# Last layer of a four-layer graph network: eleven dense tiles, scores from three bf16 rows, a third of the copies on VectorE

## What was changed

In layer 3 tile 9 joins the dense tiles, so that there are 11 dense tiles (88 chunks) and 21 sparse ones with 150 slots, and the plan of that layer is laid out for 2.15 us a step in place of 2.7. Layers 1 and 2 keep ten. One mask more is gathered, made and stored in the prelude, after tiles 4 and 10 in place of after tile 6.

The first dense tile of layer 3 still makes its scores with the f32 product. The ten others use a bf16 product with three rows: the key numbers `h @ a2` are read with the rows (column D of the table), transposed by TensorE at step 6, split by VectorE into three bf16 parts that add up to them, stored to DRAM and loaded back as three rows of 4096; a left side of ones adds the three.

In layer 3 VectorE copies every third chunk of transposed probabilities from PSUM to SBUF; ScalarE copies the others. `hs_rows` becomes one column wider.

```diff
 HEAD = 9
+HEAD3 = 10
...
-        self.dense = list(range(HEAD)) + [LAST]
-        self.sparse = [t for t in range(HEAD, tiles) if t != LAST]
+        self.dense = list(range(head)) + [LAST]
+        self.sparse = [t for t in range(head, tiles) if t != LAST]
...
-    plan = Plan(T, 2.7)
+    plans = {1: Plan(T, HEAD, 2.7), 2: Plan(T, HEAD, 2.7), 3: Plan(T, HEAD3, 2.15)}
...
-        hs_rows = sb("hs_rows", [P, T, D])
+        hs_rows = sb("hs_rows", [P, T, D + 1])
...
+        f2_dram = nc.dram_tensor("f2_rows", (3, N), BF16).ap()
+        f2_rows = landing[0:3, N // 2:N].bitcast(BF16)
+        f2_parts = landing[0:T, 3 * P * 4:27 * P // 2].bitcast(BF16).rearrange("t (c p) -> t c p", c=3)
+        f2_rest = landing[0:T, 27 * P // 2:29 * P // 2].bitcast(F32)
+        f2_ones = landing[0:3, 29 * P // 2:15 * P].bitcast(BF16)
...
+        def copied(layer, g):
+            if layer == 3 and g % 3 == 2:
+                return pT_moved, g // 3 + 1
+            return pT_copied2, chunks_before(layer) + g + 1 - ((g + 1) // 3 if layer == 3 else 0)
...
@@ SyncE
+                for m in range(EXTRA):
+                    sp.wait_ge(mask_made, 2 * (m + 1))
+                    sp.dma_start(mask_rows[mask_tile(m)], masks[m % 2]).then_inc(mask_stored[m % 2], 16)
...
+                        columns = W3R if layer == 3 else D
...
+                    if layer == 3:
+                        sp.wait_ge(f2_split, 1)
+                        sp.dma_start(f2_dram.rearrange("c (t p) -> t c p", p=P), f2_parts).then_inc(f2_stored, 16)
+                        sp.wait_ge(f2_stored, 16)
+                        sp.dma_start(f2_rows, f2_dram).then_inc(f2_in, 16)
...
@@ GpSimd, prelude
-                    if t == 0:
-                        gather_mask(0)
-                    if t == 9:
-                        gather_mask(1)
+                    if t in (0, 7, 13):
+                        gather_mask((0, 7, 13).index(t))
...
@@ TensorE
+                        if g == 8 and layer == 3:
+                            pe.wait_ge(f2_ones_ready, 1)
+                            pe.wait_ge(f2_in, 16)
...
-                        pe.matmul(bank, lhs, part, start=True, stop=False)
+                        if layer == 2 or n == 0:
+                            pe.matmul(bank, qT[n] if layer == 2 else w_a2[:, :], part, start=True, stop=False)
+                        else:
+                            pe.matmul(bank, f2_ones, f2_rows[:, c * 512:(c + 1) * 512], start=True, stop=False)
...
-                            pe.wait_ge(pT_copied2, first + g - 1)
+                            pe.wait_ge(*copied(layer, g - 2))
...
-                        pe.wait_ge(pT_copied2, first + g + 1)
+                        pe.wait_ge(*copied(layer, g))
...
+                        if layer == 3 and g == 6:
+                            pe.wait_ge(rowT_copied, rowT_issued)
+                            pe.transpose(ps_t[0:T, 0:P], hs_rows[:, :, D], ident[:, :]).then_inc(f2T_ready, 1)
...
@@ ScalarE
-                    if t == 6:
-                        make_mask(0)
-
-                make_mask(1)
+                    if t in (4, 10):
+                        make_mask((4, 10).index(t))
+
+                make_mask(EXTRA + 1)
...
-                        if 0 <= g - 11 < CHUNKS:
+                        if 0 <= g - 11 < plan.chunks and copied(layer, g - 11)[0] is pT_copied2:
                             copy_probs(g - 11)
...
@@ VectorE
+                    def move_probs(g):
+                        dve.wait_ge(pT_ready2, first + g + 1)
+                        dve.wait_ge(pv_done2, first + g - 1)
+                        dve.tensor_copy(pT[:, g % 2, :], ps_big[:, 2 + g % 2, :]).then_inc(pT_moved, 1)
...
+                        if layer == 3 and g == 6:
+                            dve.wait_ge(f2T_ready, 1)
+                            step(dve.tensor_copy(f2_parts[:, 0, :], ps_t[0:T, 0:P]))
+                            step(dve.tensor_tensor(f2_rest, ps_t[0:T, 0:P], f2_parts[:, 0, :], ALU.subtract))
+                            step(dve.tensor_copy(f2_parts[:, 1, :], f2_rest))
+                            dve.tensor_tensor(f2_parts[:, 2, :], f2_rest, f2_parts[:, 1, :], ALU.subtract).then_inc(f2_split, 1)
...
+                        if 0 <= g - 11 < plan.chunks and copied(layer, g - 11)[0] is pT_moved:
+                            move_probs(g - 11)
```

More of the change, by code:

```diff
@@ L247, in build @@
         W3R = D + 1
-        ND, NS = len(plan.dense), len(plan.sparse)
-        CHUNKS, GROUPS = plan.chunks, (T - LONGER) // 4
-        WIDE = plan.slots[plan.sparse[0]]
+        ND, GROUPS = len(plans[1].dense), (T - LONGER) // 4
+        EXTRA = HEAD3 - HEAD
+        WIDE = plans[1].slots[plans[1].sparse[0]]
         flat = adj_groups[:, :, :, :].rearrange("p b g w -> p (b g w)")
@@ L296, in build @@
         tables = [nc.dram_tensor(f"table{layer}", (N + 1, widths[layer]), F32).ap() for layer in range(LAYERS)]
-        mask_rows = [nc.dram_tensor(f"mask{n}", (P, N), BF16).ap() for n in range(ND)]
+        mask_rows = {t: nc.dram_tensor(f"mask{t}", (P, N), BF16).ap() for t in plans[3].dense}
+        f2_dram = nc.dram_tensor("f2_rows", (3, N), BF16).ap()
[3 more added lines that the diff above has]
+        f2_ones = landing[0:3, 29 * P // 2:15 * P].bitcast(BF16)
         sorted_rows = nc.dram_tensor("sorted_rows", (N, W_X + 2 * D), U32).ap()
@@ L398, in build @@
         mask_in = [sem(f"mask_in{i}") for i in range(2)]
+        pT_moved = sem("pT_moved")
+        f2_ones_ready = sem("f2_ones_ready")
+        f2T_ready = sem("f2T_ready")
+        f2_split = sem("f2_split")
+        f2_stored = sem("f2_stored")
+        f2_in = sem("f2_in")
         final_ready = sem("final_ready")
@@ L425, in stores_before, with mask_tile @@
         def stores_before(n, b):
-            return len([m for m in range(n) if m % 2 == b and m != ND - 1])
+            return len([m for m in range(n) if m % 2 == b and m != EXTRA + ND - 1])
+        def mask_tile(m):
+            return HEAD + m if m < EXTRA else m - EXTRA if m < EXTRA + ND - 1 else LAST
         def mask_loads(layer, n):
@@ L435, in scatters_before, with dense_before, sparse_before, chunks_before @@
             return LONGER // 4 + T // 4 * (layer - 1)
+        def dense_before(layer):
+            return sum(len(plans[i].dense) for i in range(1, layer))
+        def sparse_before(layer):
+            return sum(len(plans[i].sparse) for i in range(1, layer))
+        def chunks_before(layer):
+            return sum(plans[i].chunks for i in range(1, layer))
+        def copied(layer, g):
+            if layer == 3 and g % 3 == 2:
+                return pT_moved, g // 3 + 1
+            return pT_copied2, chunks_before(layer) + g + 1 - ((g + 1) // 3 if layer == 3 else 0)
         def gathers_first(t):
-            return sum(plan.slots[i] - EARLY for i in range(t % 3, t + 1, 3))
+            return sum(plans[1].slots[i] - EARLY for i in range(t % 3, t + 1, 3))
         def gathers_done(layer, k):
             last = [i for i in range(LONGER) if i % 3 == k % 3][-1]
-            each = sum(plan.slots[plan.sparse[i]] for i in range(k % 3, NS, 3))
-            return gathers_first(last) + (layer - 1) * each + sum(plan.slots[plan.sparse[i]] for i in range(k % 3, k + 1, 3))
+            each = [[plans[i].slots[t] for t in plans[i].sparse] for i in range(1, layer + 1)]
+            return gathers_first(last) + sum(sum(e[k % 3::3]) for e in each[:-1]) + sum(each[-1][k % 3:k + 1:3])
         x_again = sem("x_again")
@@ L522, in sparse @@
                     else:
-                        sp.wait_ge(pv_done2, CHUNKS * (layer - 1))
+                        sp.wait_ge(pv_done2, first)
                     for b in range(4):
@@ L664, in gather_slots @@
                         if k >= 3:
-                            pool.wait_ge(gather_used, LONGER + NS * (layer - 1) + k - 2)
+                            pool.wait_ge(gather_used, LONGER + sparse_before(layer) + k - 2)
                         for s in range(plan.slots[t]):
@@ L684, in sparse @@
                     for g in range(-6, plan.steps):
-                        for k in range(NS):
+                        for k in range(len(plan.sparse)):
                             if g == (plan.start[k - 3] + 3 if k >= 3 else k - 6):
@@ L848, in sparse @@
                 for layer in range(1, LAYERS):
-                    first = CHUNKS * (layer - 1)
+                    plan, first = plans[layer], chunks_before(layer)
                     def transpose_group(c):
@@ L911, in transpose_u @@
                         pe.wait_ge(u_ready2, T * (layer - 1) + f + 1)
+                        if layer == 3 and f == 0:
+                            pe.wait_ge(f2_split, 1)
                         pe.wait_ge(rowT_copied, rowT_issued)
@@ L935, in delta_product @@
                             if plan.late(f):
-                                pe.wait_ge(s_used, CHUNKS)
+                                pe.wait_ge(s_used, plan.chunks)
```

(29 more changed lines are left out.)

75 lines of the change are left out of this document (38 added, 37 removed).

## The program it belongs to

```python
x = x + L0(relu(layernorm(x)), adj)          # maximum over the neighbours
x = x + L1(relu(layernorm(x)), adj, ...)     # softmax(q k^T, masked) v, two linear layers with relu
x = x + L2(relu(layernorm(x)), adj, ...)     # softmax(leaky_relu((x w0) x^T + b0), masked) x
hidden = relu(layernorm(x))
h = hidden @ W                               # layer 3
e = (h @ a1)[:, None] + (h @ a2)[None, :]    # one number per query row + one number per key column
e = where(e > 0, e, 0.2 * e)
e = where(adj > 0, e, -9e15)
out = x + elu(softmax(e, axis=1) @ h)
```

## Where the time went without the edit

| what | value |
|---|---|
| median of 3 runs | 1332.63 us (1327.61 to 1332.77) |
| profiled execution | 1325.7 us, span 1323.9 us |
| busy over the span: PE, DVE, ACT, POOL | 703.4, 941.5, 729.7, 912.2 us |
| layer 3, from its first gather to the end | 1075.3 to 1323.9 us |
| gathers in layers 1 to 3 | 480, 160 a layer |

### Profiler output for the unedited kernel

How to read it: one execution, slowest core, us unless ns; L and a number is a source line. 1 busy time by engine, 2 the same in 40 slices (tenths; PEclk the granted TensorE clock), 3 DMA queues, 4 the chain that set the end, 5 groups by cost and what they waited for, 6 DMA issues and landing times.

```text
span 1323.9 us, 15130 instructions
## 1 busy us (share of the span) xinstructions
PE 703.4 (53%) x4092; PEld 517.4 (39%) x4092; DVE 941.5 (71%) x2725; ACT 729.7 (55%) x1551; POOL 912.2 (69%) x964
## 2 busy tenths in 40 slices
PE   0000000000000034668899874899999759999985
PEld 0000000000000023346677673477776635767774
DVE  6999869887750632558799774888888637676764
ACT  6634343432030144438687764787887547677762
POOL 1777777777766773776677654777777557777776
PEclk9999999999999999989999985999999869999997
DMA  9988877873138621745556133333232344434321
GB/s 319 327 295 286 263 239 250 281 261 113 46 101 261 119 87 49 241 146 172 201 173 209 50 132 94 116 86 117 84 116 56 101 105 116 117 86 116 85 53 44
DMA packets 100816, 202.31 MB, mean 153 GB/s; under 512 B 17701, under 2 KB 47401, under 8 KB 95609
## 3 DMA queue, kind: packets, MB, share of 16 engines
q1 hardware_dynamic: 64760, 114.31, 25.1%
q0 software_dynamic: 31808, 84.90, 23.4%
q10 hardware_dynamic: 4160, 2.10, 0.5%
HBM read 174.48 MB, written 26.76 MB: 152 GB/s over the span
## 4 chain that ended last, share of the span: by engine, by line
POOL 28%; PE 20%; DVE 17%; issue 15%; DMA 11%; ACT 9%; POOLq 0%; ACTq 0%; SPq 0%; DVEq 0%
POOL adj_groups L668 13%; POOL work L607 7%; PE ps_acc L905 6%; DMA work<-table,early_slots 6%; PE ps_big L878 5%; DVE rows L1405 3%; PE ps_big L893 3%; DVE work L1707 3%; POOL sorted_rows L617 3%; POOL work L647 3%; ACT work L1160 2%; DMA adj_groups<-in_adj_dram,node 2%; POOL out_dram L636 2%; DVE work L1699 1%; DVE work L1673 1%
## 5 line engine op out<-in xcount | busy, mean ns | idle before, releaser
L668 POOL DMA_INDIRECT adj_groups<-table,rows x480 | 455.4, 949 | 164.7 <-issue 144.3
L607 POOL DMA_INDIRECT work<-table,early_slots x256 | 246.2, 962 | 112.8 <-issue 105.3
L905 PE MATMUL ps_acc<-hs_rows,pT 128*128 128x128 f32 x1920 | 265.4, 283 | 19.5 <-DVE u_s L1726 11.7
L905 PEld LDWEIGHTS ps_acc<-hs_rows,pT 128*128 128x128 f32 x1920 | 243.6, 199 | 21.9 <-issue 21.8
L1648 DVE CUSTOM_DVE_ANT_0 work<-ps_big,adj_groups 128x512 f32<-128x512 f32 x240 | 164.7, 687 | 95.8 <-ACT adj_groups L1153 74.1
L1055 ACT ACTIVATE hT<-adj_groups,minus_half 128x4096 bf16<-128x4096 int32 x32 | 118.7, 3708 | 161.9 <-DMA adj_groups<-in_adj_dram 161.8
L1168 ACT ACTIVATE pT<-ps_big 128x512 f32<-128x512 f32 x240 | 143.0, 596 | 107.1 <-PE ps_acc L905 102.9
L1366 DVE FIND_INDEX8 found_at<-ones,adj_groups 128x8 uint32<-128x520 int32 x256 | 177.0, 693 | 0.0
L893 PEld LDWEIGHTS ps_big<-ident,work 128*128 128x128 f32 x960 | 122.6, 145 | 106.3 <-ACT pT L1168 58.8
L725 PE MATMUL ps_big<-onehot_b,before_b 128*128 128x400 bf16 x2 | 0.8, 514 | 292.9 <-DVE onehot_b L1436 292.9
L893 PE MATMUL ps_big<-ident,work 128*128 128x128 f32 x960 | 148.5, 279 | 12.6 <-ACT pT L1168 12.6
(11 more groups left out here) (226 smaller groups left out, 1368.6 us busy)
## 6 DMA issues: line engine op xcount, KB each, us to landing
adj_groups<-in_adj_dram SPq DMA_DIRECT2D x32, 2048.0 KB, 9.5
adj_groups<-mask SPq DMA_DIRECT2D x20, 1024.0 KB, 4.9
mask<-adj_groups SPq DMA_DIRECT2D x10, 1024.0 KB, 4.1
adj_groups<-table,rows POOLq DMA_INDIRECT x480
hs_rows<-table SPq DMA_DIRECT2D x12, 512.0 KB, 6.5
work<-table,early_slots POOLq DMA_INDIRECT x256
rows<-sorted_rows SPq DMA_DIRECT2D x1, 2304.0 KB, 16.0
rows<-in_x_dram SPq DMA_DIRECT2D x4, 512.0 KB, 6.1
```

Of the source, the lines that this page charges most:

```text
L607: pool.indirect_dma_start(early_rows[:, b, k, :], None, tables[0], bass.IndirectOffsetOnAxis(ap=early_slots[:, b, k:k + 1], axis=0))\
L668: pool.indirect_dma_start(gathered[k % 3][:, s * width:(s + 1) * width], None, tables[layer], bass.IndirectOffsetOnAxis(ap=rows[:, t, s:s ...
L905: mm = pe.matmul(ps_acc[:, 0:D], pT[:, g % 2, b * P:(b + 1) * P], hs[:, j, :], start=(j == 0), stop=(j == T - 1))
```

## A guess before measuring

It took TensorE and GpSimd, both full in the last layer, as the bound, so both had to shorten. About 10 us gained there against 3.7 us for the mask: about -6 us from 1332.6 us, so 1326 us, between 1315 and 1336 us.

## On the chip

Slower: a run takes 1.3% more time than it did.

| what | before | after |
|---|---|---|
| median (lowest to highest) | 1330.39 us, 4 runs (1327.61 to 1332.77) | 1345.74 us, 4 runs (1345.61 to 1348.14) |
| profiled execution, its span | 1325.7, 1323.9 us | 1345.8, 1344.1 us |
| first gather of layer 1, of layer 3 | 528.5, 1075.3 us | 536.6, 1085.7 us |
| layer 3, from its first gather to the end | 248.6 us | 258.4 us |

The change made the kernel slower: ratio 1.0134, 95% interval 1.011 to 1.0158. The profiled executions differ by 20.2 us and the medians by 15.4 us: the execution before that was profiled took 1325.7 us, less than any of the four timed runs, so differences read from the two traces are some us too large.

A forecast was written before the change was run, and what follows sets the result against it.

The forecast's parts named there:

- the overlap: Last layer: VectorE's step runs beside GpSimd, so 88 steps last about as long as 80 old ones less 10 us.
- that guess: Last layer: VectorE's new step, with its waits, is some 2.2 to 2.3 us.
- The old step: Middle of the last layer before the change: 61 chunks fit into 160 us, 2.62 us a chunk.
- GpSimd's 12.5 us: Last layer: 10 of 160 gathers go, 1.25 us each, 12.5 us less; about 10 us of it given back.
- The forecast of under 2.0 us of work a chunk: TensorE, last layer: bf16 score product at most 0.38 us for 1.03 us, leaving under 2.0 us a chunk.
- The mask: Prelude: one more mask to make, where ScalarE's chain sets the pace, costs 3.7 us.
- The split of the key numbers: Early last layer: split and two transfers stall TensorE once while GpSimd has work; taken as hidden.
- The named way to lose: Last layer: ScalarE-VectorE handover holds step near 2.62 us; eight chunks add 21 us, about 1350 us; slower by over 0.5%: 0.14.

## Review

### Why the prediction was wrong

**The measured cause.** The change makes the kernel slower because the eleventh dense tile does not pay in layer 3, and because its mask lengthens the prelude, by some 7 us in the traces. With the eleventh tile, its mask and its plan taken back, and the bf16 scores and VectorE's copies kept, the kernel took 1329.09 us, 1.0016 times the kernel before (0.9996 to 1.0036); that run takes the three back together. In layer 3 the main reason is a wait: VectorE, which walks its work in program order, stopped in its new copies until TensorE had finished the product that still read the buffer, 33.2 us in the layer. It came late to the sparse tiles, GpSimd waited 26.1 us for gather buffers, and the last gather of the layer started 13.8 us later than before. With a third buffer for the copied probabilities, and all else as changed, the ratio fell from 1.0134 to 1.0042 (1345.74 to 1336.58 us). With the copies on ScalarE it fell to 1.0081 (1338.15 us). The third buffer also ended a wait of ScalarE's own copies (37.6 us); how much of the gain is due to that was not told apart.

**The step that failed** was the overlap: "VectorE's step, with its waits some 2.2 to 2.3 us, now runs beside GpSimd", so that 88 steps would take 10 us less than 80 had. VectorE did not run beside GpSimd, it held GpSimd up for the 26.1 us. The dense side gained nothing either: the step was 2.30 us from the first to the last dense product, the upper end of that guess, and 88 of them took 202.4 us where 80 old ones took 202.8 us. The old step had been taken too long, as 2.62 us, from the 61 chunks in 160 us of the layer's middle; by it a new step of 2.27 us would have gained 10 us. From the first to the last product the old step was 2.53 us, so that the new one had to be (202.8 - 10) / 88 = 2.19 us, below the guess itself. The guess added 0.1 to 0.2 us of waits to a sum of busy times, one engine at a time. But the wait of a copy is part of VectorE's step, 33.2 / 88 = 0.38 us on average, and it depends on TensorE's progress in the same step; it is seen by asking what a new instruction waits for, not by adding its 0.69 us.

**GpSimd's 12.5 us.** The term was right in kind: 150 gathers were issued in place of 160, at 0.95 us and 0.30 us of issue as before. It was wrong to book it as a gain. A gather of a sparse tile waits until VectorE has freed the buffer three tiles before, and VectorE was late: GpSimd waited 26.1 us for it, where in this layer it had waited for nothing of VectorE's. The gathers took 244.3 us in place of 230.5. Putting the sparse tiles at earlier steps (a plan for 2.45 us a step in place of 2.15) brought the last gather 12.2 us forward, but the dense products then lasted 10.3 us longer and the kernel took 1348.22 us: the plan alone was not the cause. With the third buffer GpSimd still waited 12.7 us, which is all that ten gathers save. No run put the third buffer and the earlier sparse tiles together.

**TensorE.** The forecast of under 2.0 us of work a chunk was nearly right. With the third buffer TensorE was busy 151.83 of 160 us, for 74 chunks of products, 2.05 us each, at a step of 2.13 us. The 88 chunks then took 187.8 us, 15 us less than the 202.8 us before, but the layer as a whole came to 245.8 us against 248.6 us, in two profiled executions that both lie some 5 us under their kernels' medians: a gain of 3 us, which the mask takes back.

**The mask.** Forecast 3.7 us, for ScalarE's two halves: the term was too small. The first gather of layer 1 came 8.1 us later, and without the mask 6.2 us earlier again; in eight traces, five with the mask and three without, the two groups lie 5.4 us apart at the least. In that part of the prelude VectorE waited 17.7 us for ScalarE in place of 9.6 us. Its waits for the slots of a tile, before which a mask's gather of 2 MB is issued, summed to 38.4 us in place of 38.9 us, so the gather is not seen to add anything. Why pieces of 3.7 us cost twice that in the chain stays open, and so does what remains of it at the end: without the mask the kernel's time fell only from 1345.74 to 1342.52 us, which is within the noise of the two.

**The split of the key numbers** was taken as hidden. It was not quite: TensorE's first product with the three rows waited 1.97 us for their load, and the 10 us from 1110 us on ran at a granted clock of 0.50, where the kernel before stood at 1.00 at the same distance into the layer (1100 to 1110 us). The first dense product came 31.8 us after the layer's first gather, before 29.6 us. That is about 2 us on the dense side; no run took it away.

**The named way to lose** (the handover between ScalarE and VectorE holds the step near the old 2.62 us, and the time is about 1350 us) is the one that came nearest, with TensorE in ScalarE's place and at a step of 2.30 us. That its 1350 us lies close to the measured 1345.74 us is partly luck: its own terms, 1332.6 + 21 + 3.7, make 1357 us, and eight more steps did not lengthen the dense side; the sparse side, which it left out, was late.

### What to carry to other kernels

Before moving work to an engine with idle time, look at what the moved instruction waits for and what stands behind it in that engine's program order: 0.69 us copies stopped VectorE for 33.2 us, and a third buffer gave back some 9 us where the change had lost 15. Work taken from a full engine (here ten gathers, 12.5 us) is only a gain if whoever frees its buffers keeps its pace; read this from the wait in front of the gathers, which went from none to 26.1 us. A step that a forecast multiplies by 80 or 88 is better taken from the first to the last instruction of its kind than from a count in a stretch: 2.62 us against 2.53 us was 7 us over the layer. And where two ends are balanced by a fixed plan, moving the plan trades one end for the other unless the engine that both share has time to give.

### What the runs showed of the hardware

In layer 3 after the change TensorE's granted clock fell twice behind a gap of TensorE, as two places of the trace show. In the kernel before, with TensorE busy 155.21 of the 160 us from 1130 to 1290 us, the granted clock was 0.99. After the change, the windows of the early layer 3 (span, then PE, PEld, DVE, ACT, POOL, granted clock) read:

```profile
1100.00:1110.00 10.00, 6.93 (x19) 1.85 (x16) 5.46 (x19) 5.41 (x9) 7.56 (x9) 0.84 0.50 162
1110.00:1120.00 10.00, 8.26 (x28) 4.91 (x28) 6.23 (x13) 7.07 (x15) 7.56 (x9) 0.50 0.21 55
1120.00:1130.00 10.00, 9.02 (x65) 7.20 (x66) 7.34 (x20) 7.03 (x15) 7.56 (x9) 0.98 0.50 158
```

TensorE stood idle for 1.97 us until 1106.64 us, waiting for the load of the three rows. The granted clock was 1.00 up to 1106 us and 0.50 from 1107 to 1120 us, the lower of its levels (1.2 GHz in place of 2.4), and four transposes took 1.06 us there where they take 0.60 us at full clock. A second time it fell behind the idle 2.26 us that ended at 1174.68 us, and a dense product took 1.75 us where it takes 1.06 us. The Trainium skill, in "TensorE: Matmul & The Clock Gate", Part 1, says that "the default state is throttled, and activity releases the throttle". This trace agrees: the lower level stands right behind the two gaps, and the full one came back while TensorE was working without a pause (2.00 of the 2 us from 1118 to 1120 us).
